# Gamma, mean and beta of a similarity layer norm moved from two VectorE passes to TensorE and the exponential's scale

### What is the reference?

```python
def _L0_xattn_ref(p, k_v, W_k, b_k, ln_gamma, ln_beta):
    EPS = 1e-06
    IMAGE_DIMS = 512
    kv = k_v @ W_k.T + b_k
    out = jnp.einsum('bij,bjd->bid', p, kv)
    scale = IMAGE_DIMS ** (-0.5)
    sim = jnp.einsum('bid,bjd->bij', out, kv) * scale
    mu = jnp.mean(sim, axis=-1, keepdims=True)
    var = jnp.var(sim, axis=-1, keepdims=True)
    sim = (sim - mu) * jax.lax.rsqrt(var + EPS) * ln_gamma + ln_beta
    attn = jax.nn.softmax(sim, axis=-1)
    return attn
...
x = x + jnp.tanh(g_xattn[0]) * _L0_xattn_ref(_layernorm(x, axis=-1), ctx_512, L0_xattn_W_k, L0_xattn_b_k, L0_xattn_ln_gamma, L0_xattn_ln_beta)
x = x + jnp.tanh(g_ffn[0]) * _L0_ffn_ref(_layernorm(x, axis=-1), L0_ffn_w_norm, L0_ffn_w_gv, L0_ffn_w_out)
x = x + jnp.tanh(g_xattn[1]) * _L1_xattn_ref(_layernorm(x, axis=-1), ctx_512, ctx_512, L1_xattn_Wc, L1_xattn_bc)
x = x + jnp.tanh(g_ffn[1]) * _L1_ffn_ref(_layernorm(x, axis=-1), L1_ffn_gate_w, L1_ffn_w1, L1_ffn_w2, L1_ffn_w3, L1_ffn_sw1, L1_ffn_sw2, L1_ffn_sw3)
```

### What was edited?

The two VectorE passes over each tile of similarities are gone. After the statistics TensorE computes each tile a second time into the same PSUM buffer: `outT` against `kvT * gamma` (the product is made by GpSimd, into the buffer of the context), and adds to it a matmul of two rows on the contraction, the negated mean and the deviation of each token against gamma and beta. The two numbers of each token are put into a tile `shift` by VectorE, transposed by TensorE, and copied back to SBUF by VectorE. VectorE takes the maxima from PSUM and multiplies them by the reciprocal deviation; the exponential reads PSUM and applies that deviation as its scale. The waits move with it: the copy of the next queries into `outT`, and the reuse of the PSUM tiles, now wait for the second matmuls and the exponentials. Gamma and beta are loaded as rows by 8 small DMAs instead of beta's broadcast, and some semaphores are shared to free their numbers (the later stages change in that alone; those hunks are left out).

```diff
--- before.py
+++ after.py
@@ -119,6 +119,7 @@
         self.round = c.sb("round", [P, 1])
         self.mhalf = c.sb("mhalf", [P, NT])
         self.s_zero = c.sem("slots_zeroed")
+        self.s_vpe, self.s_rstd = c.sem("variance"), c.sem("rstd")
 
         self.wexp = c.sb("wexp", [P, 2, NT])
         self.slot = c.sb("slot", [P, 2, NT], U32)
@@ -137,7 +138,10 @@
         raw = k.raw
         sums = c.sb("sums", [P, NCH])
         mean, scale = c.sb("mean", [P, 2]), c.sb("scale", [P, 2])
-        gamma, beta = c.sb("gamma", [P, S]), c.sb("beta", [P, S])
+        gamma = c.sb("gamma", [P, S])
+        affine = c.sb("affine", [P, S])
+        shift, shiftT = c.sb("shift", [P, P]), c.sb("shiftT", [P, P])
+        shifted = shift[:].rearrange("p (i r) -> p r i", i=TB)
         bkrow, bk = c.sb("bkrow", [P, CTX]), c.sb("bk", [P, 1])
         WkT, ctxT = c.sb("WkT", [P, CTX]), c.sb("ctxT", [P, B, S])
         xn = [c.sb(f"xn{i}", [P, TB, S]) for i in range(2)]
@@ -149,13 +153,15 @@
         vpe, rstd = c.sb("vpe", [P, NT]), c.sb("rstd", [P, NT])
         st2, mv2 = c.sb("st2", [P, TB, 6]), c.sb("mv2", [P, TB, 2])
         vpe2, rs2 = c.sb("vpe2", [P, TB]), c.sb("rs2", [P, TB])
+        top = c.sb("top", [P, TB])
         r2 = c.sb("r2", [P, TB])
         nmax, rsum, coef = c.sb("nmax", [P, TB]), c.sb("rsum", [P, TB]), c.sb("coef", [P, TB])
         psT = [c.ps(f"psT{i}", [P, S]) for i in range(2)]
         psK = [c.ps(f"psK{i}", [P, S]) for i in range(2)]
         psS = [c.ps(f"psS{i}", [P, S]) for i in range(TB)]
         tot = psK[1][:, 0:NCH]
-        s_w = [c.sem(f"w_loaded{i}") for i in range(NCH)]
+        psF = psT[0][:, 0:P]
+        s_w = [c.sem(f"w_loaded{i}") for i in range(GV)]
         s_ctx, s_small = c.sem("ctx_loaded"), c.sem("small_loaded")
         s_x = [c.sem(f"x_loaded{b}") for b in range(B)]
         s_ones, s_id0, s_id = c.sem("ones_made"), c.sem("constants_cleared"), c.sem("constants_made")
@@ -166,9 +172,12 @@
         s_kvT_ps, s_kv_ps, s_kvT, s_kv = c.sem("kvT_ps"), c.sem("kv_ps"), c.sem("kvT"), c.sem("kv")
         s_T_ps, s_T = c.sem("xnT_ps"), c.sem("xnT")
         s_o_ps, s_o = c.sem("outT_ps"), c.sem("outT")
-        s_sim, s_sim_read = c.sem("sim_ps"), c.sem("sim_read")
+        s_aff = c.sem("affine_loaded")
+        s_sim, s_stats = c.sem("sim_ps"), c.sem("sim_stats")
         s_vpe2, s_r2 = c.sem("sim_variance"), c.sem("sim_rstd")
-        s_lin, s_e = c.sem("sim_normed"), c.sem("exps")
+        s_shift, s_shiftT_ps, s_shiftT = c.sem("shift"), c.sem("shiftT_ps"), c.sem("shiftT")
+        s_gkv, s_lin = c.sem("gkvT"), c.sem("sim_normed_ps")
+        s_max, s_e = c.sem("sim_max"), c.sem("exps")
         s_dve = c.sem("vector_order")
         block = ctx.enter_context(nc.Block())
         wq = [k.wgv[:, i, :] for i in range(GV)] + [
@@ -179,14 +188,17 @@
             for b in range(B):
                 sp.dma_start(k.X[:, TB * b:TB * (b + 1), :],
                              io.x[b].rearrange("(k p) d -> p k d", p=P)).then_inc(s_x[b], 16)
-            sp.wait_ge(s_small, 128)
+            for i in range(TB):
+                sp.dma_start(affine[32 * i:32 * i + 1, :], io.gamma.rearrange("(a j) -> a j", a=1)).then_inc(s_aff, 16)
+                sp.dma_start(affine[32 * i + 1:32 * i + 2, :], io.beta.rearrange("(a j) -> a j", a=1)).then_inc(s_aff, 16)
+            sp.wait_ge(s_small, 112)
             for i in range(GV):
                 sp.dma_start(raw[:, i, :], io.w_gvT[i * P:(i + 1) * P, :]).then_inc(s_w[i], 16)
             for i in range(NCH - GV):
                 sp.wait_ge(s_cut, i + 1)
                 sp.dma_start(raw[:, i, :].rearrange("p (c n) -> p c n", c=8),
                              io.w_outT[i * 1024:(i + 1) * 1024, :].rearrange("(c p) n -> p c n", p=P)
-                             ).then_inc(s_w[GV + i], 16)
+                             ).then_inc(s_w[i], 16)
 
         @block.gpsimd
         def _(pool):
@@ -194,6 +206,7 @@
             pool.memset(k.ident[:], 0.0).then_inc(s_id0, 1)
             pool.memset(k.identb[:], 0.0).then_inc(s_id0, 1)
             pool.memset(k.ones[:], 1.0).then_inc(s_ones, 1)
+            pool.memset(shift[:], 0.0).then_inc(s_ones, 1)
             pool.memset(k.onesb[:], 1.0).then_inc(s_id0, 1)
             pool.memset(k.round[:], ROUND).then_inc(s_id0, 1)
             pool.memset(k.below[:], 1.0).then_inc(s_id0, 1)
@@ -209,6 +222,11 @@
                 ts = slice(TB * b, TB * (b + 1))
                 pool.tensor_tensor(rstd[:, ts], vpe[:, ts], k.mhalf[:, ts], ALU.pow).then_inc(s_rstd, 1)
             for b in range(B):
+                pool.wait_ge(s_kvT, b + 1)
+                pool.wait_ge(s_kv_ps, b + 1)
+                if b == 0:
+                    pool.wait_ge(s_small, 112)
+                pool.tensor_tensor(ctxT[:, b, :], kvT[b % 2][:], gamma[:], ALU.mult).then_inc(s_gkv, 1)
                 pool.wait_ge(s_vpe2, b + 1)
                 pool.tensor_tensor(r2[:], vpe2[:], k.mhalf[:, 0:TB], ALU.pow).then_inc(s_r2, 1)
 
@@ -230,6 +248,8 @@
                     n = TB * b + j
                     if n >= 2:
                         pe.wait_ge(s_T, n - 1)
+                    if b >= 2 and j == 0:
+                        pe.wait_ge(s_shiftT, b - 1)
                     for i in range(TB):
                         last = nc.tensor.transpose(psT[n % 2][:, i * P:(i + 1) * P],
                                                    xn[b % 2][:, i, j * P:(j + 1) * P], k.ident[:])
@@ -245,9 +265,21 @@
                 pe.wait_ge(s_o, b + 1)
                 for i in range(TB):
                     if b >= 1:
-                        pe.wait_ge(s_sim_read, TB * (b - 1) + i + 1)
+                        pe.wait_ge(s_e, TB * (b - 1) + i + 1)
                     nc.tensor.matmul(psS[i][:], outT[:, i * P:(i + 1) * P], kvT[b % 2][:],
                                      start=True, stop=True).then_inc(s_sim, 1)
+                if b == 0:
+                    pe.wait_ge(s_aff, 128)
+                pe.wait_ge(s_gkv, b + 1)
+                pe.wait_ge(s_T, TB * min(b + 2, B))
+                pe.wait_ge(s_shift, b + 1)
+                nc.tensor.transpose(psF, shift[:], k.ident[:]).then_inc(s_shiftT_ps, 1)
+                for i in range(TB):
+                    pe.wait_ge(s_stats, TB * b + i + 1)
+                    nc.tensor.matmul(psS[i][:], outT[:, i * P:(i + 1) * P], ctxT[:, b, :], start=True, stop=False)
+                    if i == 0:
+                        pe.wait_ge(s_shiftT, b + 1)
+                    nc.tensor.matmul(psS[i][:], shiftT[32 * i:32 * i + 2, :], affine[32 * i:32 * i + 2, :], start=False, stop=True).then_inc(s_lin, 1)
 
             def total(chunks, read):
                 pe.wait_ge(s_abs, chunks.stop)
@@ -272,6 +304,7 @@
                 act.wait_ge(s_kvT_ps, b + 1)
                 if b >= 2:
                     act.wait_ge(s_sim, TB * (b - 1))
+                    act.wait_ge(s_gkv, b - 1)
                 act.activation(kvT[b % 2][:], psK[0][:], ACT.Identity, bias=bk[:, 0:1]).then_inc(s_kvT, 1)
                 for j in range(TB):
                     act.wait_ge(s_T_ps, TB * b + j + 1)
@@ -282,18 +315,18 @@
             def queries_read(b):
                 act.wait_ge(s_o_ps, b + 1)
                 if b:
-                    act.wait_ge(s_sim, TB * b)
+                    act.wait_ge(s_lin, TB * b)
                 act.activation(outT[:], psK[0][:], ACT.Copy).then_inc(s_o, 1)
 
             def exps(b):
                 for i in range(TB):
-                    act.wait_ge(s_lin, TB * b + i + 1)
-                    act.activation(prob[:, i, :], prob[:, i, :], ACT.Exp, bias=nmax[:, i:i + 1],
+                    act.wait_ge(s_max, TB * b + i + 1)
+                    act.activation(prob[:, i, :], psS[i][:], ACT.Exp, bias=nmax[:, i:i + 1], scale=rs2[:, i:i + 1],
                                    accum_out=rsum[:, i:i + 1]).then_inc(s_e, 1)
 
             def magnitudes(chunks):
                 for i in chunks:
-                    act.wait_ge(s_w[i], 16)
+                    act.wait_ge(s_w[i % GV], 16 * (i // GV + 1))
 
                     act.activation(wq[i], raw[:, i % GV, :], ACT.Abs, accum_out=sums[:, i:i + 1]).then_inc(s_abs, 1)
 
@@ -307,10 +340,10 @@
             act.dma_start(WkT[:], io.WkT).then_inc(s_ctx, 16)
             act.dma_start(ctxT[:], io.ctxT.rearrange("b d j -> d b j")).then_inc(s_ctx, 16)
             act.dma_start(bk[:], io.b_k.rearrange("(p a) -> p a", a=1)).then_inc(s_small, 16)
-            for dst, src in ((bkrow[:], io.b_k), (gamma[:], io.gamma), (beta[:], io.beta), (k.gates[:, 0:2], io.g_xattn),
+            for dst, src in ((bkrow[:], io.b_k), (gamma[:], io.gamma), (k.gates[:, 0:2], io.g_xattn),
                              (k.gates[:, 2:4], io.g_ffn), (k.wnorm[:], io.w_norm), (k.bc[:], io.bc)):
                 act.dma_start(dst, src.partition_broadcast(P)).then_inc(s_small, 16)
-            act.wait_ge(s_small, 128)
+            act.wait_ge(s_small, 112)
```

(73 more changed lines are left out.)

### What did one profiled run look like?

How to read it: one execution, slowest core, us unless ns; L and a number is a source line. 1 busy time by engine, 2 the same in 40 slices (tenths; PEclk the granted TensorE clock), 3 DMA queues, 4 the chain that set the end, 5 groups by cost and what they waited for, 6 DMA issues and landing times. The chain is left out here.

```text
span 1376.2 us, 22613 instructions
## 1 busy us (share of the span) xinstructions
PE 1055.2 (77%) x7550; PEld 606.3 (44%) x7551; DVE 834.8 (61%) x1449; ACT 573.2 (42%) x876; POOL 508.5 (37%) x325
## 2 busy tenths in 40 slices
PE   4640599999367777777787676999998999999920
PEld 2320244444134444544444343555555566555510
DVE  3898799998677989878876576222222222222225
ACT  1665366666357656565546142111112333333300
POOL 1100210010416748657676651740002522266236
PEclk8875799999669999979989778999999999999965
DMA  8211000000320029500000031530005644677348
GB/s 306 126 55 67 0 1 0 0 0 0 79 44 1 2 64 389 191 0 1 1 1 1 4 125 39 206 126 0 0 0 174 208 139 139 205 263 242 99 130 259
DMA packets 67155, 126.83 MB, mean 92 GB/s; under 512 B 5728, under 2 KB 26464, under 8 KB 66592
## 3 DMA queue, kind: packets, MB, share of 16 engines
q1 hardware_dynamic: 48640, 86.16, 18.2%
q10 hardware_dynamic: 13344, 23.21, 5.1%
q0 software_dynamic: 5120, 16.78, 3.7%
HBM read 82.09 MB, written 44.04 MB: 92 GB/s over the span
## 5 line engine op out<-in xcount | busy, mean ns | idle before, releaser
L871 POOL TENSOR_TENSOR gqa_E_lo<-gqa_E 128x1024 bf16<-128x1024 f32 (+1 forms) x128 | 196.4, 1565 | 133.5 <-ACT gqa_E L1087 133.5
L1414 POOL TENSOR_TENSOR moe_place<-moe_place 128x3840 bf16<-128x3840 f32 x18 | 118.5, 6585 | 276.7 <-DMA moe_place<-in_w2T 270.7
L1765 DVE TENSOR_TENSOR moe_hT<-moe_psH,moe_hT 128x256 bf16<-128x256 f32 x72 | 30.5, 424 | 244.8 <-ACT moe_hT L1616 244.8
L1184 DVE TENSOR_REDUCE gqa_mx<-gqa_psM 128x1 f32<-128x512 f32 x256 | 161.8, 681 | 24.4 <-PE gqa_psM L921 23.3
L1514 PE MATMUL moe_psY<-moe_place,moe_hT 128*128 (+3 forms) x648 | 159.3, 390 | 9.1 <-DVE moe_hT L1766 5.1
L921 PE MATMUL gqa_psM<-gqa_KT,gqa_QT 96*128 96x512 bf16 (+1 forms) x256 | 106.2, 421 | 42.2 <-DVE gqa_mx L1184 38.9
L1087 ACT ACTIVATE gqa_E<-gqa_psS 128x1024 f32<-128x1024 f32 x128 | 124.8, 1029 | 11.5 <-PE gqa_psS L944 10.7
L1611 ACT ACTIVATE moe_sg<-moe_psA 128x352 f32<-128x352 f32 x72 | 33.3, 463 | 213.4 <-PE moe_psA L1495 213.4
L514 PE MATMUL ffn_psG<-first_wgv,ffn_hqT 128*128 128x512 bf16 x512 | 118.1, 385 | 1.4 <-ACT ffn_hqT L569 1.4
L1514 PEld LDWEIGHTS moe_psY<-moe_place,moe_hT 128*128 128x128 bf16 (+1 forms) x648 | 63.3, 98 | 81.6 <-issue 15.5
L1197 DVE TENSOR_TENSOR gqa_E_lo<-gqa_E 128x640 bf16<-128x640 f32 x64 | 77.8, 1215 | 20.8 <-ACT gqa_E L1087 19.0
(11 more groups left out here) (243 smaller groups left out, 1999.9 us busy)
## 6 DMA issues: line engine op xcount, KB each, us to landing
tokens_sorted<-gqa_zeros SPq DMA_DIRECT2D x12, 1024.0 KB, 13.2
moe_place<-in_w1T SPq DMA_DIRECT2D x16, 704.0 KB, 4.7
moe_place<-in_w3T SPq DMA_DIRECT2D x16, 704.0 KB, 6.9
moe_xin<-tokens_sorted ACTq DMA_DIRECT2D x40, 256.0 KB, 2.7
experts_out<-moe_y ACTq DMA_DIRECT2D x40, 256.0 KB, 3.4
first_raw<-in_w_gvT SPq DMA_DIRECT2D x4, 2048.0 KB, 14.2
experts_out<-gqa_zeros SPq DMA_DIRECT2D x8, 1024.0 KB, 13.3
moe_place<-in_w2T SPq DMA_DIRECT2D x16, 512.0 KB, 8.0
```

The lines of the kernel that those rows point to most:

```text
L871: pool.tensor_tensor(E_lo[h][:, c0:c1], E[h][:, c0:c1], E_hi[h][:, c0:c1], ALU.subtract).then_inc(s_elp, 1)
L1184: dve.tensor_reduce(mx[:, h, i:i + 1], psM[i % 2][:], AX.X, ALU.max, negate=True).then_inc(s_mx, 1)
L1414: pool.tensor_tensor(wlo[:, slot, 0:main], w[:, slot, 0:main], whi[:, slot, 0:main], ALU.subtract).then_inc(s_lo, 1)
```

### What were the times without the change?

| quantity | value |
|---|---|
| time, median of 3 runs | 1376.16 us (1375.87 to 1376.17) |
| span of the profiled execution | 1376.2 us |
| busy in the span: TensorE (PE) | 1055.2 us (77%) |
| VectorE (DVE) | 834.8 us (61%) |
| ScalarE (ACT) | 573.2 us (42%) |
| GpSimd (POOL) | 508.5 us (37%) |
| mean granted TensorE clock | 0.889 |

### What happened to the run time?

New time over old: 1.0526, so slower.

The changed kernel takes 1450.07 us (median of 4 runs, 1448.48 to 1450.52), against 1376.01 us of the kernel before, measured beside it: a ratio of 1.0526, with a 95% interval of 1.0511 to 1.0541. It is 74 us slower. The forecast was 1415 us, 39 us slower, with a range up to 1428.

The account below looks back on a forecast made before the run. VectorE was taken to bound the middle of the first stage. Some 15 us saved if nothing waited, but a loop between engines delays the rounding 46 us, about 6 come back, the stage ends 40 us later: 1415 us, range 1395 to 1428.

Parts of the forecast that it names:

- a loop: First stage: the work moved off VectorE enters a loop between engines; the stage ends near 173.5 us, 40 us later.
- the two VectorE passes that are saved: VectorE, first stage: two passes of 2.73 us for each of 4 batches go, 21.8 us; some 15 saved if nothing waited.
- the second matmuls: TensorE, first stage: 16 more matmul records per batch, 7.2 us, about 9 after an idle stretch; they hold back the next queries.
- the copy of the queries: Copy into outT waits for the second matmuls' end; for batch 1 it moves from 43.3 us to about 53.8.
- the keys of the batch after next: VectorE idles for the keys of batch 2; those of batch 3 come after second matmuls that end near 85 us.
- the small operations: VectorE, first stage: operations on the shifts, the turned copy and the scaled maxima give back about 6 us.
- the rounding: ScalarE, first weights: moves from 79.2 us to about 125, 46 us later; behind it about 6 us come back.

### Why the prediction missed

**What was right.** The forecast was slower, by a loop: the two VectorE passes that are saved are work of an engine that will then wait, while the second matmuls enter a chain that every batch passes once, and hold back the copy of the queries, ScalarE's work on the weights behind it, and the keys of the batch after next. All of these waits are in the trace. VectorE's busy time in the first stage fell from 102.61 to 90.43 us, and its idle time rose from 31 to 111 us. (That is 12.2 us less work, not 15: of the 21.8 us of the two passes the small operations gave back 9.7, by difference, not 6. It matters little, since VectorE waits.) The copies of the queries wait 78.5 us for the second matmuls, and ScalarE's first rounding starts at 147.19 us, not at 79.18.

**The step that failed.** The second matmuls were put at 7.2 us a batch, or 9 after idle time, by the durations of other float32 matmuls of 512 columns in this stage. They took 15.93 us in each of the four batches. Every other one contracts over only 2 rows, and these were priced as if they would run at the clock of the others. The granted clock stayed at 0.50 through all four stretches, though TensorE had no gap in them, and with the change between 2 and 128 rows a matmul started every 2.00 us, not every 1.70 as between 128-row matmuls at the same clock. What else came late follows from this one term: the copy of the queries of batch 1 at 61.81 us, where 53.8 was forecast, and the rounding at 147.19, where 125 was. The stage ended 68.2 us later, where 40 had been forecast.

**What showed it.** With the 2 rows padded by zeros to 128, and the order of the work left as it was, the clock rose in every batch, the second matmuls took 8.5 to 9.9 us, and the kernel 1419.5 us, 30.6 less. The copy of batch 1 then came at 55.70 us and the rounding at 126.49, close to the forecast's 53.8 and 125. The second stage began at 174.7 us; the forecast had the first end at 173.5, and the whole at 1415 us. So each engine's order of work was followed rightly, and one duration was wrong by about 7 us in each of four batches.

**The main cause of the outcome.** The change turned 12 us of VectorE's work in a stage that VectorE bounded into a serial chain between four engines, and it made the TensorE part of this chain run at half clock. The first stage grew by 68.2 us, and 61.0 of it came back in three steps:

| taken away | second stage begins | time, median |
|---|---|---|
| nothing (the changed kernel) | 201.90 us | 1450.1 us |
| the half clock and the change of rows, by padding to 128 rows | 174.68 us | 1419.5 us |
| the wait of the queries' copy, by a second buffer of `outT` | 179.13 us | 1424.6 us |
| both | 150.53 us | 1398.3 us |
| both, and the shifts ahead of the residual | 140.90 us | 1388.1 us |
| (kernel before) | 133.69 us | 1376 to 1378 us |

The two-row matmuls are the largest part (27.2 us of the stage by the padding: the half clock, and within it about 2.3 us a batch, an estimate, for the change between 2 and 128 rows). The wait of the copy is the second (22.8), the shifts' place behind the residual the third (9.6). The first two nearly add (by the stage 50.0 us alone and 51.4 together, by the median times 56.0 and 51.8), so they are mostly two losses and not one. The starts of the second stage are those of one execution each, and the first similarities of batch 0 already start between 37.68 and 39.59 us in these six kernels, so steps of up to 2 us in this column say nothing. The last 7.2 us were not taken apart. VectorE still waits in the kernel with all three taken away: it is busy for 89.36 of 140.90 us there.

**Two rows, or changing between two and 128?** With the four two-row matmuls put first and on the same two partitions, so that they ran one after the other, they stayed at a granted clock of 0.50 for 7.1 us in every batch, and the clock rose only in the 128-row matmuls behind them. With 128 rows throughout it had risen within 6.3 us in every batch. So it is the two-row matmuls themselves; changing the form at every matmul is not needed for it. (All four tiles got the numbers of the first one in that kernel; only its first stage was read.) No run has a number of rows between 2 and 128. The Trainium skill says in "TensorE: Matmul & The Clock Gate", section "What's actually happening", that the throttled state is the default and that activity releases it, by how busy TensorE has been. Taken as busy time, that would have put the clock up within the stretches of 15.93 us without a gap; the trace does not agree, and the measurement decides: a matmul of two rows shows as busy and did not raise it.

### What carries over to other kernels?

When work moves from one engine to another, price it in the form that it will have there: a two-row matmul by itself took as long here as a 128-row one at the same clock (0.89 and 0.85 us a record at 0.50), and it also kept the clock at half for the 128-row ones beside it (15.93 us in place of 8.5 to 9.9). Then look at what the receiving engine's program order, and the buffers that its new work keeps, hold back: here a second buffer of one 256 KB tile was worth 25 us by itself. Work taken from the engine that bounds a stage is only a gain if the engine has something to do while the moved work runs.

### What did the runs show of the hardware that was not expected?

- Four two-row float32 matmuls on partitions 0, 32, 64 and 96, issued back to back, took 2.09 us together; on the same two partitions they took 7.19 us, 3.4 times as long. The Trainium skill has this in "TensorE: Matmul & The Clock Gate", section "Why this matters for your kernels": small contractions sliced at multiples of 32 partitions run at the same time. The runs here agree. In the changed kernel nothing of it is gained, since a 128-row matmul stands between any two of them; putting the two-row ones first took the kernel from 1450.1 to 1422.4 us (one run).
- Alternating costs time beside the clock. At a granted clock of 0.50 a matmul in the alternating order takes 2.00 us from start to start (47.62 to 49.62 us in the changed kernel), with all weights padded to 128 rows 1.70 (47.06 to 48.76 in that run). The Trainium skill says in "TensorEngine Tiling (Array Packing)", section "Key Properties", that a change of the tiling mode drains TensorE; these rows agree with it, but no run separates the drain from other reasons.
- While GpSimd multiplied `kvT` by gamma (1.40 us from 78.57 us), VectorE's four residual operations, which were running, took 3.75 us; without it they took 2.74, and the longest single one was 1.75 us against 0.75 before. With the shifts put ahead of the residual the multiplication came before the residual (68.16 to 69.43 us, the residual from 70.67), and the residual took 2.74 again; VectorE's small operation on the shifts, which now ran beside the multiplication, took 1.15 us in place of 0.15. The Trainium skill says in "SBUF — State Buffer", section "SBUF: two separate sides", that a VectorE operation with two SBUF inputs and a GpSimd operation that reads SBUF exclude each other. The trace agrees.
